# Setup order, where GpSimd's row work is placed, and two-sided edge sums in a four-layer graph network

## The edit

In `setup`, the destinations are loaded first and `x` comes by ScalarE's queue; each array has a semaphore of its own; only the last column of tiles is padded; ScalarE copies the transposes, squares all blocks and scales them; VectorE finds blocks by rounding and limits by one fused pass and one reduce; GpSimd makes the edge rows, the source index and the remainders of the weights, and SyncE stores the rows. `build` has no GpSimd work left. The bias rows (on one partition now) and the edge groups are made by GpSimd in `prop`. In `edge`, `hot` and the bank of the sums are in two places by parity, VectorE makes `hot` ahead of adding the previous sums, and TensorE has five more matmuls per group on a tile of zeros, into a bank that nothing reads. `EdgeRows` itself is unchanged. The diff, cut:

```diff
# setup_phase
-            by_parts(sp, g.x, io["x"].rearrange("(b p) d -> p b d", p=B), s_x)
...
+            whole(0)
             sp.wait_ge(s_pad, 4)
-            for r, a in zip(raw, (io["dst"], io["src"], io["w"], io["ea"])):
-                sp.dma_start(r[:, 0:CT - 1, :],
-                             a[0:128 * (CT - 1) * TE].rearrange("(c q p) -> q c p", q=128, p=TE)).then_inc(s_in, 16)
-                sp.dma_start(r[0:rows, CT - 1, :],
-                             a[128 * (CT - 1) * TE:full * TE].rearrange("(q p) -> q p", p=TE)).then_inc(s_in, 16)
-                sp.dma_start(r[rows:rows + 1, CT - 1, 0:tail],
-                             a[full * TE:E].rearrange("(q p) -> q p", q=1)).then_inc(s_in, 16)
+            rest(0)
+            for i in (1, 2, 3):
+                whole(i)
+                rest(i)
+            edges.sync(sp)
...
-            pool.memset(raw[0][:], PAD).then_inc(s_pad, 1)
-            for r in raw[1:]:
-                pool.memset(r[:], 0).then_inc(s_pad, 1)
+            pool.memset(raw[0][:, CT - 1, :], PAD).then_inc(s_pad, 1)
+            for a in raw[1:]:
+                pool.memset(a[:, CT - 1, :], 0).then_inc(s_pad, 1)
...
+            pool.tensor_scalar(pid[:], pid[:], STEP, None, ALU.mult).then_inc(s_const, 1)
...
-            pool.memset(g.spans[:], 0)
-            pool.memset(g.counts[:], 0)
-            pool.memset(ones[:], 1.0).then_inc(s_const, 1)
+            pool.memset(g.spans[:], 0).then_inc(s_lim, 1)
+            pool.memset(g.counts[:], 0).then_inc(s_lim, 1)
+            pool.memset(half(g.one_w3, 1), 1.0)
...
+            pool.wait_ge(s_in[0], 48)
+            pool.wait_ge(s_in[3], 48)
+            edges.pool(pool)
+            pool.wait_ge(s_out, 2)
+            pool.tensor_copy(g.src_idx[:], src_t[:])
+            for i, part in enumerate((half(g.w12, 1), half(g.w12, 0))):
+                pool.wait_ge(s_cut, i + 1)
+                pool.tensor_tensor(w_t[:], w_t[:], part, ALU.subtract).then_inc(s_left, 1)
...
+            pe.wait_ge(s_f[0], 1)
+            turned(0, dst_q)
+            pe.wait_ge(s_f[1], 1)
+            turned(1, src_q)
             for i in range(2):
+                pe.wait_ge(s_diag, i + 1)
+                if i:
+                    pe.wait_ge(s_out, 1)
                 for c in range(CT):
...
-                                     diag[:, i, c, :], start=True, stop=True)
-            last.then_inc(s_bc, 1)
-            pe.wait_ge(s_lim, 1)
+                    last = pe.matmul(place(0 if i else 3, c), ones[:], diag[:, i, c, :], start=True, stop=True)
+                last.then_inc(s_bc, 1)
+            pe.wait_ge(s_in[2], 48)
+            turned(2, raw[2])
...
+        @block.scalar
+        def _(a):
+            by_parts(a, g.x, io["x"].rearrange("(b p) d -> p b d", p=B), s_x)
+            for i, out in enumerate((g.dst, src_t, w_t)):
+                a.wait_ge(s_tr, i + 1)
+                a.activation(out[:], pair(i), ACT.Copy).then_inc(s_out, 1)
+            a.wait_ge(s_out, 3)
+            a.activation(half(g.w12, 1), w_t[:], ACT.Copy).then_inc(s_cut, 1)
+            a.wait_ge(s_mean, 1)
+            for b in range(NB):
+                last = a.activation(sq[:, b, :], g.x[:, b, :], ACT.Square, bias=m[:, b:b + 1],
+                                    accum_out=var[:, b:b + 1])
+            last.then_inc(s_var, 1)
+            a.wait_ge(s_left, 1)
+            a.activation(half(g.w12, 0), w_t[:], ACT.Copy).then_inc(s_cut, 1)
+            a.wait_ge(s_v, 1)
+            a.activation(var[:], var[:], ACT.Sqrt).then_inc(s_sd, 1)
+            a.wait_ge(s_left, 2)
+            a.activation(half(g.one_w3, 0), w_t[:], ACT.Copy)
+            a.wait_ge(s_r, 1)
+            for b in range(NB):
+                a.activation(g.h[:, b, 0:D], g.x[:, b, :], ACT.Relu, bias=mr[:, b:b + 1], scale=r[:, b:b + 1])
...
+            v.wait_ge(s_in[1], 48)
+            v.tensor_copy(src_q[:], raw[1][:]).then_inc(s_f[1], 1)
+            v.wait_ge(s_x, LANDED)
+            do(v.tensor_reduce(m[:], g.x[:], AX.X, ALU.add))
+            v.tensor_scalar(m[:], m[:], -1.0 / D, None, ALU.mult).then_inc(s_mean, 1)
+            v.wait_ge(s_out, 2)
+            do(v.tensor_scalar(blk[:], src_t[:], 1.0 / B, 0.5 / B - 0.5, ALU.mult, ALU.add))
+            do(v.tensor_scalar(blk[:], blk[:], ROUND, ROUND, ALU.add, ALU.subtract))
+            v.scalar_tensor_tensor(g.lane[:], blk[:], -float(B), src_t[:], ALU.mult, ALU.add)
+            v.scalar_tensor_tensor(g.key[:], g.dst[:], float(NB), blk[:], ALU.mult, ALU.add)
+                v.wait_ge(s_bc, i + 1)
+                for k in range(2):
+                    at = 2 * i + k
+                    do(v.scalar_tensor_tensor(pt[at][:], pair(0 if i else 3), thr[:, at:at + 1], pid[:],
+                                              ALU.is_gt if i else ALU.is_lt, ALU.subtract if i else ALU.add))
+                    do(v.tensor_reduce(lim[:, at:at + 1], pt[at][:], AX.X, ALU.min))
+            do(v.tensor_tensor(n_of[:], lim[:, 0:2], lim[:, 2:4], ALU.add))
+            do(v.tensor_scalar(n_of[:], n_of[:], -1.0 / STEP, 1.0, ALU.mult, ALU.max))
+            do(v.scalar_tensor_tensor(both[:, 0:2], lim[:, 0:2], RANGE / STEP, n_of[:], ALU.mult, ALU.add))
+            v.scalar_tensor_tensor(both[:, 2:3], n_of[:, 0:1], float(RANGE), n_of[:, 1:2], ALU.mult,
+                                   ALU.add).then_inc(s_lim, 1)
+            v.wait_ge(s_var, 1)
+            v.tensor_scalar(var[:], var[:], 1.0 / D, EPS, ALU.mult, ALU.add).then_inc(s_v, 1)
+            v.wait_ge(s_sd, 1)
+            do(v.reciprocal(r[:], var[:]))
+            v.tensor_tensor(mr[:], m[:], r[:], ALU.mult).then_inc(s_r, 1)
+                v.tensor_reduce(g.ends[:, k, :], pair(0 if i else 3)[0:1, :].rearrange("a (n t) -> a n t", t=4), AX.X, op)
...
# taken out of build_phase
-        @block.gpsimd
-        def _(pool):
-            edges.pool(pool)
-            biases(pool)
...
             load_gate_weights(sp, io, w, s_weights)
-            edges.sync(sp)
...
# propagation_phase
+        @block.gpsimd
+        def _(pool):
+            biases.pool(pool)
+            groups(pool)
...
+                    biases.wait(pe)
...
# new
+def edge_groups(g, ph):
+    ends = g.ends
+    s_ends = ph.sem("ends")
+    ROUND = 1.5 * 2 ** 23
+    def run(pool):
+        do = Chain(pool, s_ends)
+        do(pool.tensor_scalar(ends[:], ends[:], float(N - 1), None, ALU.min))
+        do(pool.tensor_scalar(ends[:], ends[:], 1.0 / B, 0.5 / B - 0.5, ALU.mult, ALU.add))
+        do(pool.tensor_scalar(ends[:], ends[:], ROUND, ROUND, ALU.add, ALU.subtract))
+        do(pool.tensor_scalar(ends[:, 0, :], ends[:, 0, :], float(RANGE), 1.0, ALU.mult, ALU.add))
+        do(pool.tensor_tensor(ends[:, 0, :], ends[:, 0, :], ends[:, 1, :], ALU.add))
+        do(pool.tensor_copy(g.groups[:], ends[:, 0, :]))
+    return run
+class bias_rows:
+    def __init__(self, g, io, w, ph, work):
+        self.g, self.io, self.w = g, io, w
+        n = g.bias_rows.shape[1]
+        self.left = work[0:1, 0:n]
+        parts = work[0:1, n:n + 3 * n // 2].bitcast(BF16)
+        self.parts = [parts[:, i * n:(i + 1) * n] for i in range(3)]
+        self.s_bin, self.s_bias, self.s_rows = ph.sem("bin"), ph.sem("bias"), ph.sem("bias_rows")
+    def wait(self, eng):
+        eng.wait_ge(self.s_rows, 48)
+    def pool(self, pool):
+        g, w, left = self.g, self.w, self.left
+        rows = [self.io[name].rearrange("(a k) -> a k", a=1) for name in ("Wq_b", "Wk_b", "mb1")]
+        for at, k, row in zip((BIAS_QK, BIAS_QK + HEADS * D, BIAS_MESSAGE, BIAS_EDGE), (HEADS * D, HEADS * D, D, D),
+                              (*rows, self.io["mw1"][2 * D:2 * D + 1, :])):
+            pool.dma_start(left[:, at:at + k], row).then_inc(self.s_bin, 16)
+        do = Chain(pool, self.s_bias)
+        do(pool.tensor_copy(left[:, 0:D], w.bih[0:1, 2 * D:3 * D]))
+        do(pool.tensor_tensor(left[:, D:3 * D], w.bih[0:1, 0:2 * D], w.bhh[0:1, 0:2 * D], ALU.add))
+        do(pool.tensor_copy(left[:, 3 * D:4 * D], w.bhh[0:1, 2 * D:3 * D]))
+        pool.wait_ge(self.s_bin, 64)
+        for i, part in enumerate(self.parts):
+            do(pool.tensor_copy(part, left))
+            if i < 2:
+                do(pool.tensor_tensor(left, left, part, ALU.subtract))
+            pool.dma_start(g.bias_rows[i:i + 1, :], part).then_inc(self.s_rows, 16)
+        pool.wait_ge(self.s_rows, 48)
...
# edge_phase
-        hot = [ph.sb(f"hot{s}", [128, GT, B]) for s in range(SLOTS)]
+        hot = ph.sb("hot", [128, 2, GT * B])
...
+        still = ph.sb("still", [128, W], BF16)
...
-        SUMS = SLOTS
+        SUMS, IDLE = SLOTS, 7
...
+            pool.memset(still[:], 0.0).then_inc(s_still, 1)
...
+            def side(n):
+                return v.snap(n & 1, min_val=0, max_val=1)
             def add_sums(n):
-                v.wait_ge(s_sum, n)
+                v.wait_ge(s_sum, n + 1)
                 v.wait_ge(s_added, n)
```

(103 more changed lines are left out.)

147 lines of the change are left out of this document (36 added, 111 removed).

## The computation

```python
h = relu(layernorm(x)); x = x + L0(h, edge_weight, src, dst, ...)   # two weighted means, linear layers, GRU gate
h = relu(layernorm(x)); x = x + L1(h, src, dst, edge_weight, ...)   # three hops of a weighted sparse product
h = relu(layernorm(x)); x = x + L2(h, edge_index, ...)              # linear attention and four graph orders
h = relu(layernorm(x)); x = x + L3(h, edge_index, edge_attr, ...)   # edge messages, below

def L3(h, edge_index, edge_attr, ...):
    m_in = concatenate([h[src], h[dst], edge_attr], axis=1)
    msg = relu(m_in @ msg_w1 + msg_b1) @ msg_w2 + msg_b2
    agg = segment_sum(msg, dst, num_segments=n)
    upd = relu(concatenate([h, agg], axis=1) @ upd_w1 + upd_b1) @ upd_w2 + upd_b2
    return h + upd
```

## Where the time went without the edit

| what | value |
|---|---|
| median of three runs | 4359.96 us (4353.99 to 4360.02) |
| the profiled execution: its own time, its span | 4348.9 us, 4347.1 us |
| busy PE / DVE / ACT / POOL | 3458.5 / 1530.1 / 1228.8 / 818.1 us |
| mean granted clock of TensorE | 0.898 |
| setup phase | 0 to 76.5 us |
| first and last gather of the edge phase | 3014 and 4273 us |

### Profiler output for the unedited kernel

How to read it: one execution, slowest core, us unless ns; L and a number is a source line. 1 busy time by engine, 2 the same in 40 slices (tenths; PEclk the granted TensorE clock), 3 DMA queues, 4 the chain that set the end, 5 groups by cost and what they waited for, 6 DMA issues and landing times. The chain is left out here.

```text
span 4347.1 us, 81151 instructions
## 1 busy us (share of the span) xinstructions
PE 3458.5 (80%) x23430; PEld 2425.0 (56%) x23431; DVE 1530.1 (35%) x4257; ACT 1228.8 (28%) x3843; POOL 818.1 (19%) x839
## 2 busy tenths in 40 slices
PE   2887778888988989897899999995665666666666
PEld 1334445566764444343799999994444444445454
DVE  8766556666760210002441111123222222222223
ACT  1455556677860210002432221212000000000000
POOL 3100000000000000000000000001666565656552
PEclk7999999999999999997999999997777777777777
DMA  2001111223349378993343222251222222222221
GB/s 58 0 29 44 58 58 58 87 88 102 102 134 237 92 184 188 204 210 88 80 124 88 74 80 73 67 145 35 66 65 64 60 64 57 63 61 63 59 59 40
DMA packets 120584, 381.40 MB, mean 88 GB/s; under 512 B 32903, under 2 KB 75262, under 8 KB 106556
## 3 DMA queue, kind: packets, MB, share of 16 engines
q1 hardware_dynamic: 95090, 326.87, 28.2%
q0 software_dynamic: 25216, 51.44, 5.4%
HBM read 294.59 MB, written 83.62 MB: 87 GB/s over the span
## 5 line engine op out<-in xcount | busy, mean ns | idle before, releaser
L2076 POOL DMA_INDIRECT edge_rows<-src_table,src_idx x784 | 759.5, 969 | 501.8 <-issue 195.3
L571 ACT ACTIVATE build_scaled<-build_lanes,w 128x128 f32<-128x128 bf16 x1132 | 440.2, 404 | 496.1 <-DVE build_lanes L529 468.9
L2179 PE MATMUL edge_ps<-edge_hot,edge_act 128*128 128x125 f32 x1760 | 305.9, 329 | 312.1 <-DVE edge_hot L2111 241.7
L2179 PEld LDWEIGHTS edge_ps<-edge_hot,edge_act 128*128 128x128 f32 x1760 | 288.6, 239 | 467.3 <-DVE edge_hot L2111 305.4
L529 DVE TENSOR_SCALAR build_lanes<-key_id,lane,one_w 128x128 f32<-128x128 f16 x1132 | 402.7, 356 | 382.3 <-PE build_ps L642 284.3
L642 PE MATMUL build_ps<-build_keys,build_scaled 128*128 128x300 bf16 (+1 forms) x2264 | 504.0, 305 | 29.0 <-ACT build_scaled L571 24.4
L634 PE MATMUL build_ps<-build_keys,build_lanes 128*128 128x300 bf16 (+1 forms) x1132 | 350.6, 310 | 170.3 <-DVE build_keys L531 149.2
L1041 PE MATMUL prop_ps<-prop_rows,y 125*128 125x500 f32 (+1 forms) x1050 | 413.6, 552 | 52.3 <-DMA prop_rows<-adj_rows 45.4
L2204 ACT ACTIVATE edge_act<-edge_ps 128x512 f32<-128x512 f32 x196 | 117.1, 597 | 1159.9 <-remote 654.7
L531 DVE TENSOR_SCALAR build_keys<-key_id,key,win_base 128x300 bf16<-128x300 f16 (+1 forms) x1132 | 423.7, 374 | 0.8
L1263 POOL TENSOR_SCALAR qk_half_b<-a_wob 125x128 f32<-125x128 f32 x1 | 2.1, 2061 | 1894.0 <-DMA a_wob<-L_gnn_Wo_b_dram 1894.0
(11 more groups left out here) (386 smaller groups left out, 4331.0 us busy)
## 6 DMA issues: line engine op xcount, KB each, us to landing
prop_rows<-adj_rows SPq DMA_DIRECT2D x85, 1367.2 KB
cnt_panels<-build_cnt SPq DMA_DIRECT2D x50, 683.6 KB
adj_rows<-build_adj_t SPq DMA_DIRECT2D x25, 1367.2 KB
n<-cnt_panels SPq DMA_DIRECT2D x40, 683.6 KB
orders_panel<-cnt_panels SPq DMA_DIRECT2D x40, 683.6 KB
edge_dst_row<-dst_rows SPq DMA_DIRECT2D x196, 125.0 KB
h<-cnt_panels SPq DMA_DIRECT2D x20, 683.6 KB
prop_rows<-adj_rows SPq DMA_DIRECT2D x85, 158.7 KB
```

Of the source, the lines that this page charges most:

```text
L571: a.activation(scaled[s][:], half(lanes[s], 1), ACT.Copy, scale=g.w12[:, bass.ds(t, 1)]).then_inc(s_scaled[s], 1)
L2076: pool.indirect_dma_start(rows[s][:, i, :], None, dr.table, bass.IndirectOffsetOnAxis(ap=g.src_idx[:, t:t + 1], axis=0)).then_inc(s_rows[s ...
L2179: last = pe.matmul(ps[:, SUMS, 0:B], act[s][:, i, :], hot[s][:, i, :], start=i == 0, stop=i == GT - 1)
```

## Forecast, written ahead of the run

Setup and build were taken as bound by VectorE, the edge phase by GpSimd's gathers and TensorE in turn. 4360 - 29 (setup) - 25 (build, less contention) - 255 (edge phase) = 4051, called 4050 us, range 4015 to 4120.

## On the chip

Run time went down by 2.3%.

The changed kernel takes 4258.49 us (median of 4 runs, 4244.05 to 4265.06) against 4356.98 us for the kernel before beside it (4 runs, 4351.37 to 4360.02): a ratio of 0.977, interval 0.974 to 0.980. It is faster by 98 us, where 310 were forecast, and it lies above the range. The profiled execution took 4244.05 us, with a span of 4241.9 us.

What follows compares the result with a forecast made beforehand.

Steps and rivals of the forecast that it cites:

- Setup: about 29 us: Setup: reordered loads, work handed to ScalarE and edge groups moved away end it near 47 instead of 76.5 us.
- The contention that was feared there: Setup and propagation: contention takes back perhaps 5 of the build's 30 us, leaving 25.
- Build: GpSimd's edge and bias rows slow VectorE, worth 30 us: Build's start: GpSimd's rows slow VectorE for about 40 us; moving them away gives about 30 us.
- The edge phase: 281 us of its 1261: Edge phase: 784 gathers need 980 us back to back; 281 us are waits for TensorE, 255 of them removable.
- The fillers should raise the clock: Edge phase: five filler matmuls per group keep TensorE's clock high, where it averaged 0.74.
- TensorE's group with them should take 4.3 us: Edge phase: fillers of 0.28 us each lengthen TensorE's group from 2.9 to 4.3 us, 86% of 5.0.
- With TensorE inside the 5.0 us of four gathers, GpSimd should wait no more: Edge phase: gathers set the pace; two places for hot rows and sums remove the remaining waiting; 255 us in all.
- The slower way: Edge phase: clock stays low despite fillers, 8.6 us per group, kernel about 4730 us; chance of slower 0.04.

Runs made afterwards that it cites:

- the six experiments: Changed kernel with plain transfer: 3870.61 us; that plus memsets: 3884.98; two gathers: 3881.33; no fillers: 4229.72; edge phase of before: 4260.73; 64-row gathers: 4256.33.

## Looking back

### Why the forecast of the edge phase failed, and that of setup and build held

**Main cause of the measured time.** The gain of 98 us lies ahead of the edge phase: in the traces 27 us in setup, 30 at the start of the build, 20 later in it and 13 in propagation, which varies by as much. The edge phase, from which 255 us were forecast, gives nothing that can be measured: with the changed setup, build and propagation and the edge phase of before, the kernel took 4260.73 us (ratio 0.979 to the kernel before), and the fully changed one 4258.49 (0.977). The edge phase is paced by GpSimd's four indirect gathers per group: while they are issued, most of TensorE's finish signals are held, and the one that GpSimd waits for comes about 1.0 us after the fourth gather. A group then takes 6.2 us (medians 6.1 at a clock of 0.74 and 0.77 without fillers, 6.2 at 0.89 with them). With the gathers replaced by one plain transfer per group the same TensorE work ran in 3.93 us per group and the phase in 885 us instead of 1264.

**Setup: about 29 us, held.** It ended at 49.4 us instead of 76.5, a gain of 27. The contention that was feared there is in the trace: VectorE's `key` operation took 2.77 us beside GpSimd's work, against 1.09 for the same form in the kernel before with GpSimd idle. With the two operations ahead of it (2.20 us for 0.63, 1.70 for 1.09) that makes 3.9 us, near the 5 forecast; no run was made for setup by itself.

**Build: GpSimd's edge and bias rows slow VectorE, worth 30 us: held.** The build makes 1,132 pairs of a tile of keys and a tile of lanes on VectorE. From its start through the first 20 pairs, 30.0 us are gained, as forecast. In the kernel before, VectorE's operations beside GpSimd and after it, in two stretches, 85 to 123 us and 143 to 181 us, of the groups by line (busy us, mean ns; idle):

```profile
L531 DVE TENSOR_SCALAR build_keys<-key_id,key,win_base 128x300 bf16<-128x300 f16 x15 | 23.4, 1558 | 0.0
L529 DVE TENSOR_SCALAR build_lanes<-key_id,lane,one_w 128x128 f32<-128x128 f16 x15 | 15.1, 1007 | 2.0 <-PE build_ps L642 2.0
```

```profile
L531 DVE TENSOR_SCALAR build_keys<-key_id,key,win_base 128x326 bf16<-128x326 f16 (+1 forms) x50 | 17.9, 358 | 0.0
L529 DVE TENSOR_SCALAR build_lanes<-key_id,lane,one_w 128x128 f32<-128x128 f16 x50 | 17.3, 346 | 8.6 <-PE build_ps L642 6.7 <-issue 1.1
```

1007 ns beside GpSimd and 346 alone for the same operation. The Trainium skill, "SBUF — State Buffer", in its section on the two separate sides, says that VectorE, in an operation of a two-port mode or with two inputs in SBUF beside a GpSimd operation that reads SBUF, and GpSimd take a shared pair of ports under an exclusive lock, which whichever starts first holds for its whole instruction while the other is blocked. The rows agree in that the same operation took nearly three times as long beside GpSimd; which mode it ran in they don't show. Of the other 20 us that the build's trace gained, 18 came behind the 600th pair, where the clock of before was low for 41.0 us and that of after for 23.9. The traces of the six experiments took 546 to 549 us there, like the changed kernel's 546, against 564 before; the gain comes again, but it wasn't forecast, and no run was made for its cause.

**The edge phase: 281 us of its 1261 were taken for waits for a TensorE at low clock; fillers and second places were to make the gathers alone set the pace, which gives 255. Failed.** Its parts:

- The fillers should raise the clock: they did, from 0.74 to 0.89.
- TensorE's group with them should take 4.3 us: it took 3.93. Behind the last gather the kernel before took 2.90 per group, so the five cost 1.03 us and not the estimated 1.4.
- With TensorE inside the 5.0 us of four gathers, GpSimd should wait no more: this is the step that broke. Its idle time before the gathers was 501.8 us before, 473.0 after, and 471.5 with the fillers taken out, where the clock was 0.77. What kept these waits was a signal held during GpSimd's own gathers, which neither the clock nor a shorter TensorE could bring sooner. The forecast took GpSimd and TensorE as two machines with a time each, the longer of which sets the pace; here the one's run and the other's signal stand one after the other: four gathers, 4.7 to 5.1 us, then 1.0 us to the activation and 0.24 us to the next gather, 6.2 us in all.
- It could have been read before. A doubled identity multiply (2.02 us for 1.08) beside a wait of GpSimd looked like cause and effect; but the delay between a matmul's recorded end and what it released was there at the high clock too. The two multiplies of 1.08 us that the forecast took for TensorE's pace ended at 3602.76 and 3605.66; their activations started 2.48 and 6.35 us later:

```profile
3605.24 0.60 ACT L2204 ACTIVATE edge_act<-edge_ps 128x512 f32<-128x512 f32 x1 [4.75 <-remote]
...
3612.01 0.60 ACT L2204 ACTIVATE edge_act<-edge_ps 128x512 f32<-128x512 f32 x1 [6.17 <-remote]
```

In the changed kernel this delay shows in ScalarE's waits over the edge phase (what was waited for: us in total, times, longest):

```profile
ACT edge_act L2281 <- remote: 866.6, 150, 20.5
ACT edge_act L2281 <- PE edge_ps L2238: 278.1, 46, 12.4
```

Only 46 of 196 waits end within 1.5 us of the multiply's recorded end, and 29 within 0.1 us; with the plain transfer instead of the gathers all 196 end within 0.04 us. The semaphore updates in the traces, set against the matmuls' recorded ends, say the same: medians of 14 to 15 ns in the build, in propagation and in the orders, and of 1.5 to 3.2 us in the edge phase of both kernels.

The updates also show when the hold acts. In the changed kernel 155 identity multiplies ended within a run of gathers by their records, and 150 of them signalled only behind the run, 1.08 us (median); for the 38 that ended between two runs the median is 14 ns. The start of a run lets signals through: of the TensorE signals whose matmul ended in the first 1.5 us of a run of four, 28 of 129 came within 0.1 us; of those that ended more than 2 us into it, none of 283. In the kernel before these were 18 of 214. With two gathers per group they were 186 of 187, and none of 157.

TensorE itself stands still too. At the start of the edge phase, where 20 gathers run in a row, single matmuls of one loop, with no wait between them in the program, lie 2.1 us apart, and over the phase TensorE has pauses for which no wait is found, 231 us in all. With the plain transfer it has none. Two of the single matmuls (start, duration, idle before), and the pauses before one line's matmuls from 2950 to 4160 us (us in total, times, longest):

```profile
2946.98 0.26 PE L2222 MATMUL edge_ps<-m_w_parts,edge_ea_row 9*128 9x128 bf16 x1 [2.32 <-issue]
2949.09 0.26 PE L2222 MATMUL edge_ps<-m_w_parts,edge_ea_row 9*128 9x128 bf16 x1 [1.85 <-issue]
```

```profile
PE edge_ps L2230 <- issue: 151.4, 152, 5.0
```

The Trainium skill, "Perfetto Trace Analysis", in its section on TensorE's instructions, says that the profiler's end of a matmul is estimated; the ends in these rows may thus be early while gathers run, and the multiply itself may be what is held. These pauses speak for a held TensorE, at least in part; the runs don't tell whether signals are held besides.

**What else the runs rule out.** GpSimd busy with memsets just as long (752.3 us) left the group near 4 us: 908 us for the phase. Two gathers of 128 rows per group: 902 us. Four gathers of 64 rows, the same bytes: 1280 us. So neither GpSimd's being busy nor the bytes or rows fetched set the pace, but the number of gather instructions. That it is their unbroken run is what the signals' timing suggests; no run broke four gathers up. These three kernels and the one with the plain transfer ran once each; the 370 us between the slow one and the others are far more than the 40 us by which runs of one kernel differ here.

**The slower way (clock low in spite of the fillers, 8.6 us per group, 4730 us)** didn't come: the clock rose, and without the fillers, at 0.77, the kernel took 4229.72 us.

**Sum.** By the traces 105 us came of the 309 forecast. 240 failed to come in the edge phase (15 for 255) and 2 in setup; the build gave 20 more than its share and propagation 13, and the 5 to be taken back by contention are not missing beside setup's 2. The range of 4015 to 4120 us left no room for a wait that isn't what its row names.

**Open.** Why gathers hold TensorE or its signals; whether VectorE's and ScalarE's signals are held too (their updates are mostly missing from the records beside the gathers: at most 53 of ScalarE's 196 in the changed kernel); whether four gathers in two parts would cost less; whether the fillers cost anything (ratio 0.973 without them, 0.977 with them); what the second places by parity do by themselves; the build's later 20 us.

### What to carry to other kernels

Before a wait between two engines is put down to the slower one's work, look at the delay between the recorded end of the awaited instruction and the start of what it released: it was 0.03 to 0.04 us here where the wait was for the multiply's work, and microseconds where it was something else. Where GpSimd issues four indirect gathers in a row and itself waits for TensorE, its run plus the late signal was the pace here. Two gathers in a row, or rows brought by another queue, took 362 and 379 us off the phase, though both left rows out; raising TensorE's clock took off nothing that could be measured. A higher granted clock is worth only what the engine's work on the path is worth.

### What the runs showed of the hardware

- Four indirect gathers in a row held TensorE's visible progress: medians of 1.5 to 3.2 us from a matmul's recorded end to its semaphore, against 14 to 15 ns in the other phases, in the edge phase with GpSimd idle, and there with it busy on memsets. Two gathers in a row cost the phase 17 us (902 against 885), four 379.
- The hold sets in behind the start of a run of gathers and ends behind the run: with two gathers 186 of 187 signals came at once where the matmul ended in the run's first 1.5 us, and none of 157 where it ended more than 2 us into it; they came 0.7 us behind the run, and 1.1 us behind a run of four.
- TensorE itself paused beside the gathers: single matmuls of 0.26 us, with no wait between them, lay 2.1 us apart in a run of 20 gathers.
- A gather of 64 rows of the table takes GpSimd nearly as long as one of 128: 0.90 us and a gap of 0.30 against 0.94 and 0.30.
- Five matmuls of 512 bf16 columns on a tile of zeros per group raised the granted clock from 0.77 to 0.89, with no gain in time, since another engine set the pace.
- With a plain transfer of 512 rows per group in place of the gathers, the DMA queues together moved 86 GB/s beside TensorE at a clock of 0.98, and all 196 activations started 0.04 us behind their multiply.
